# Carrying a destination's row along its run in layer 3, with layer 2's sums taken backwards

### What does this kernel compute?

```python
# layer 2: a sum over the edges of a destination
agg = segment_sum((x * norm_out[:, None])[src], dst, n) * norm_in[:, None]
x = layernorm(x + relu((x - agg) @ W2.T + b2))

# layer 3: four statistics of h over the edges of a destination, then a gated update
m = x @ W
h = concatenate([ew * m[dst], ew * m[src], ew * ea], -1) @ Wpre + bpre
mean, std = ...                      # from segment_sum of h and of h * h
mn, mx = segment_min(h, dst, n), segment_max(h, dst, n)
out = concatenate([m, scaled copies of (mean, mn, mx, std)], -1) @ Wpost + bpost
r, z, n_ = gates of (out @ Wih + bih) and (x @ Whh + bhh)
x = layernorm(x + (1 - z) * n_ + z * x)
```

### What was edited?

Layer 2 now takes its chunks from the last to the first and scans each backwards, with the start-of-run mask of the next edge (row R_NEXT of RW), so a run's sum stands on its first edge. The list I_DSTR points to a run's first place. Layer 3 loads the XH rows of a round with plain transfers and gathers no destination rows: after the transpose, VectorE forms (mask - 1) * row and a scan, mask * carried - that, which keeps the first row of a run along the run. What each round's scan begins with (x0) comes from one row for each chunk, gathered once at the start (hidx, hrow). The copy of the transposed destination rows on ScalarE is gone, the source lists are read from the other end, and the orders of steps on PE, ACT and DVE differ. The core of the diff:

```diff
+        def chunk2(i, g):
+
+            return (L2CH - 1 - g) - L2W * i
...
 # sync: layer 3's plain loads
             def src_rows(i):
                 if i < N3:
+                    M_pe.after(sp.wait_ge, "turn_x", i - GS)
                     M_pe.after(sp.wait_ge, "turn_s", i - GS)
+                    for g in G2:
+                        sp.dma_start(ends3[i % GS][0][:, :, C * g:C * (g + 1)],
+                                     rows_at(XH, L2W * i + g)).then_inc(r3_sem[i % GS], 16)
                     for g in G2:
                         sp.dma_start(ends3[i % GS][1][:, :, C * (1 - g):C * (2 - g)],
                                      rows_at(H3, L2W * i + g)).then_inc(r3_sem[i % GS], 16)
...
+            def packed_masks(i):
+                if i < N3:
+                    M_dve.after(sp.wait_ge, "hold", i - 1)
+                    for g, half in enumerate((H, U)):
+                        sp.dma_start(mkq[half, :], MK[0, (2 * i + g) * CH:(2 * i + g + 1) * CH].partition_broadcast(C)).then_inc(mq_sem, 16)
...
 # gpsimd
             for i in range(ROUNDS2):
                 for g in G2:
-                    c = L2W * i + g
-                    if not real2(i, g):
-                        continue
+                    c = chunk2(i, g)
...
                     for t in range(4):
-                        gather_all(xd[:, t, C * g:C * (g + 1)], XR, index(I_DSTR, c, t), g3_sem[i % GS])
-                        gather(xs[:, t, C * (1 - g):C * (2 - g)], XR, index(I_SRCF, c, t), g3_sem[i % GS], edge_bound)
+                        gather(xs[:, t, C * (1 - g):C * (2 - g)], XR, index(I_SRCF, L2CH - 1 - c, t), g3_sem[i % GS], edge_bound)
...
+            pool.wait_ge(s_hidx, 16)
+            for h in range(2):
+                gather_all(hrow[:, C * h:C * (h + 1)], XR, hidx[:, :], s_hrow)
...
 # vector
-                    scan(L2.dve.done("agg"), sc[0][U, g, :], mk[U, g, 0:CH], w2[g][6][U, :],
-                         sc[0][U, (g - 1) % L2W, CH - 1:CH], ALU.mult, ALU.add)
+                    scan(L2.dve.done("agg"), sc[0][U, g, ::-1], mk[U, g, CH - 1::-1], w2[g][6][U, ::-1],
+                         sc[0][U, (g - 1) % L2W, 0:1], ALU.mult, ALU.add)
...
+            def held(i):
+                if 0 <= i < N3:
+                    M_pe.after(dve.wait_ge, "turn_x", i)
+                    dve.wait_ge(mq_sem, 32 * (i + 1))
+                    self_("hold", i - 1)
+                    stt(M_dve.done("head", i), txt, mkq, 1.0, pa[0][0][:, :], ALU.subtract, ALU.mult)
+                    self_("head", i)
+                    M_pe.after(dve.wait_ge, "centre_x", i - 1)
+                    if i == 0:
+                        dve.wait_ge(s_x0, 2)
+                    scan(M_dve.done("hold", i), y3[0], mkq, txt, x0[:, i:i + 1], ALU.mult, ALU.subtract)
...
 # vector, order of layer 3
             def l3(r):
+                sums(0, r + 1)
+                means(0, r + 1)
                 sums(1, r + 1)
+                means(1, r + 1)
+                x_(1, r + 2)
                 scaled(r)
+                var_raw(0, r + 1)
                 update(r)
-                var_raw(0, r + 1)
-                x_(1, r + 2)
-                means(1, r + 1)
                 x_(0, r + 2)
+                var(0, r + 1)
+                var_raw(1, r + 1)
                 gated(r)
+                var(1, r + 1)
                 new(r)
-                var(0, r + 1)
                 hw(0, r + 2)
+                hw(1, r + 2)
                 extremes(0, r + 2)
-                hw(1, r + 2)
-                var_raw(1, r + 1)
-                var(1, r + 1)
+                held(r + 3)
                 x4(r)
-                sums(0, r + 2)
-                means(0, r + 2)
                 extremes(1, r + 2)
...
 # tensor
                 if 0 <= i < N3:
-                    M_act.after(pe.wait_ge, "y_" + "xs"[e], i)
+                    if e:
+                        M_act.after(pe.wait_ge, "y_s", i)
+                    else:
+                        M_dve.after(pe.wait_ge, "hold", i)
                     M_dve.after(pe.wait_ge, "x_" + "xs"[e], i - 1)
                     product(pa[e][1][:, :], [(center, y3[e])], M_pe.done("centre_" + "xs"[e], i))
...
 # tensor, order of layer 3
             def l3(r):
-                centre(1, r + 2)
+                gate_x(1, r)
                 gate_x(0, r)
-                gate_x(1, r)
+                var(1, r + 2)
                 var(0, r + 2)
                 scaled(r)
                 update(r)
-                var(1, r + 2)
                 new_h(r)
                 gate_u(0, r)
                 new_i(r)
...
                 centre4(r)
                 turn_ends(0, r + 3)
                 var4(r)
+                turn_ends(1, r + 3)
+                centre(1, r + 3)
                 centre(0, r + 3)
-                turn_ends(1, r + 3)
                 rows_out(r)
```

More of the change, by code:

```diff
@@ L78 @@
 L2ROWS = ROUNDS2 * L2W * CH
+L2CH = ROUNDS2 * L2W
 DROUNDS = N // NODES // DW
@@ L245, in gnn_kernel @@
         edge_col = sb("edge_col", [2, 2])
-        rowpos = sb("rowpos", [P, NCH, 4])
+        rowhead = sb("rowhead", [P, NCH, 4])
         nout_c = sb("nout_c", [P, NT])
@@ L251, in gnn_kernel @@
         run_back = sb("run_back", [P, 4])
-        RW = nc.dram_tensor("RW", (4, SN), F32, kind="Internal").ap()
-        R_NIN, R_RCNT, R_F2, R_NEG = range(4)
+        RW = nc.dram_tensor("RW", (5, SN), F32, kind="Internal").ap()
+        R_NIN, R_RCNT, R_F2, R_NEG, R_NEXT = range(5)
         EAT = nc.dram_tensor("EAT", (4, NCH * CH), F32, kind="Internal").ap()
@@ L277, in gnn_kernel @@
         s_rw = sem("s_rw")
-        s_rowpos = sem("s_rowpos")
+        s_rowhead = sem("s_rowhead")
         s_clear = sem("s_clear")
@@ L410, in gnn_kernel @@
         M_pe = Plan(sem("s_l3_pe"), N3, [
-            ("centre_s", 2), ("r_x", 0), ("z_x", 0), ("var_x", 2), ("p", 0), ("u", 0), ("var_s", 2), ("hn", 0),
-            ("r_u", 0), ("in", 0), ("z_u", 0), ("h_dst", 2), ("h", 2), ("centre4", 0), ("turn_x", 3), ("var4", 0), ("centre_x", 3),
-            ("turn_s", 3), ("out", 0)])
+            ("z_x", 0), ("r_x", 0), ("var_s", 2), ("var_x", 2), ("p", 0), ("u", 0), ("hn", 0), ("r_u", 0), ("in", 0),
+            ("z_u", 0), ("h_dst", 2), ("h", 2), ("centre4", 0), ("turn_x", 3), ("var4", 0), ("turn_s", 3), ("centre_s", 3),
+            ("centre_x", 3), ("out", 0)])
         M_act = Plan(sem("s_l3_act"), N3, [
-            ("lnvar1", 0), ("std0", 0), ("msq0", 1), ("std1", 0), ("ln_x", 2), ("rstd_x", 2), ("hsq1", 1), ("sq_s", 2),
-            ("ln_s", 2), ("rstd_s", 2), ("r", 0), ("msq1", 1), ("zg", 0), ("n", 0), ("lnvar0", 1), ("sq4", 0),
-            ("y_x", 3), ("ln4", 0), ("rstd4", 0), ("y_s", 3), ("hsq0", 2), ("sq_x", 3), ("out", 0)])
+            ("sq_x", 2), ("std0", 0), ("ln_s", 2), ("msq0", 1), ("rstd_s", 2), ("ln_x", 2), ("rstd_x", 2), ("msq1", 1),
+            ("r", 0), ("n", 0), ("zg", 0), ("lnvar1", 1), ("lnvar0", 1), ("sq4", 0), ("ln4", 0), ("y_s", 3), ("rstd4", 0),
+            ("hsq0", 2), ("std1", 1), ("out", 0), ("sq_s", 3), ("hsq1", 2)])
         M_dve = Plan(sem("s_l3_dve"), N3, [
[3 rows of a table removed]
[3 rows of a table added]
         GS = 3
@@ L429, in gnn_kernel @@
         f2_sem = sem("s_l3_f2")
+        mq_sem = sem("s_l3_mq")
+        HX = nc.dram_tensor("HX", (1, L2CH), U32, kind="Internal").ap()
+        s_hx = sem("s_hx")
+        s_hidx = sem("s_hidx")
+        s_hrow = sem("s_hrow")
+        s_x0_pe = sem("s_x0_pe")
+        s_x0 = sem("s_x0")
+        hidx = sb("hidx", [L2CH, 1], U32)
+        x0 = sb("x0", [P, N3])
         dn = sb("dn", [P, DW, 8, TW])
@@ L470, in gnn_kernel @@
         nin2 = [ear[2], negm[0][:, 0:CH]]
-        def real2(i, g):
-            return not isinstance(i, int) or 4 * (L2W * i + g) < NTV
+        def chunk2(i, g):
+            return (L2CH - 1 - g) - L2W * i
         DP = NODES // 8
@@ L487, in gnn_kernel @@
         minmax = [work[30:32], work[32:34]]
+        gat_flat = gat[:, :, :, :].rearrange("p a b c -> p (a b c)")
+        mkq, txt, hrow = gat_flat[:, 0:CH], gat_flat[:, CH:2 * CH], gat_flat[0:L2CH, 2 * CH:2 * CH + P]
         negp = flat(d1r)[:, 0:2 * CH]
@@ L676, in _ @@
             sp.wait_ge(s_rowa, 1)
-            for k, a in ((R_NIN, sf[1][:, 0, :]), (R_RCNT, sf[2][:, 0, :]), (R_F2, sf[2][:, 1, :]), (R_NEG, ksign[:, SK - 1, :])):
+            for k, a in ((R_NIN, sf[1][:, 0, :]), (R_RCNT, sf[2][:, 0, :]), (R_F2, sf[2][:, 1, :]), (R_NEG, ksign[:, SK - 1, :]),
+                         (R_NEXT, sf[4][:, 0, :])):
                 sp.dma_start(RW[k, :].rearrange("(p f) -> p f", p=P), a).then_inc(s_rw, 16)
@@ L680, in _ @@
             sp.wait_ge(s_idx, 8)
-            sp.wait_ge(s_rw, 64)
+            sp.dma_start(HX, idx[0:1, I_DSTR, 0:4 * L2CH:4]).then_inc(s_hx, 16)
+            sp.wait_ge(s_rw, 80)
+            sp.wait_ge(s_hx, 16)
+            sp.dma_start(hidx[:, :], HX.rearrange("a c -> c a")).then_inc(s_hidx, 16)
             def row_of(k, i, g):
```

(101 more changed lines are left out.)

### Where does the old version spend its time?

How to read it: one execution, slowest core, us unless ns; L and a number is a source line. 1 busy time by engine, 2 the same in 40 slices (tenths; PEclk the granted TensorE clock), 3 DMA queues, 4 the chain that set the end, 5 groups by cost and what they waited for, 6 DMA issues and landing times.

```text
span 4793.4 us, 43631 instructions
## 1 busy us (share of the span) xinstructions
PE 2651.1 (55%) x7624; PEld 1210.8 (25%) x7624; DVE 2586.3 (54%) x3979; ACT 2274.6 (47%) x4060; POOL 2673.8 (56%) x2573
## 2 busy tenths in 40 slices
PE   0344444544422222200787777887877876877776
PEld 0222231211111111100333333333333332323222
DVE  7677774333276555600565655566655643654554
ACT  0245552222233222300677777776777763655554
POOL 7778846777667777677321222212222207777775
PEclk9866665555555555555899999999999986988887
DMA  4344432222121112122122122222221213333331
GB/s 68 86 150 176 169 146 82 63 63 64 43 54 43 49 35 49 42 56 53 54 60 63 52 66 56 59 63 57 60 65 51 63 40 105 112 103 92 98 98 57
DMA packets 335414, 355.60 MB, mean 74 GB/s; under 512 B 204883, under 2 KB 221848, under 8 KB 335190
## 3 DMA queue, kind: packets, MB, share of 16 engines
q1 hardware_dynamic: 234946, 275.77, 18.7%
q0 software_dynamic: 81536, 78.21, 7.1%
q10 hardware_dynamic: 18836, 0.60, 0.3%
HBM read 254.59 MB, written 107.03 MB: 75 GB/s over the span
## 4 chain that ended last, share of the span: by engine, by line
PE 31%; POOL 21%; issue 17%; DVE 16%; ACT 10%; DMA 3%; ACTq 1%; DVEq 1%; SPq 0%; POOLq 0%
PE ps L1716 24%; POOL T L897 5%; POOL out L897 3%; POOL gat L888 3%; POOL d1x L888 3%; POOL d1x L892 3%; ACT ksign L2088 3%; POOL eca L888 3%; DVE sc L1071 3%; PE ps L1734 3%; DVE ksign L1059 2%; PE ps L1966 2%; DVE d1s L1086 1%; DVE d1o L1068 1%; DVE d1s L1115 1%
## 5 line engine op out<-in xcount | busy, mean ns | idle before, releaser
L888 POOL DMA_INDIRECT gat<-T,idx x588 | 591.3, 1006 | 1254.8 <-PE ps L1916 1056.6
L1716 PE MATMUL ps<-ksign,mats 128*128 128x512 f32 (+1 forms) x636 | 417.9, 756 | 141.9 <-DVE ksign L1068 99.0
L1740 PE MATMUL ps<-mats,ksign 64*128 64x64 f32 (+1 forms) x540 | 85.9, 305 | 736.9 <-DVE ksign L1059 736.9
L1059 DVE TENSOR_TENSOR ksign<-ps,ksign 128x512 f32<-128x512 f32 (+1 forms) x208 | 141.9, 688 | 605.1 <-ACT ksign L2088 604.0
L2088 ACT ACTIVATE ksign<-ps 128x512 f32<-128x512 f32 (+1 forms) x301 | 179.6, 597 | 519.6 <-PE ps L1716 279.2
L888 POOL DMA_INDIRECT sc<-in_x,idxo x288 | 325.7, 1131 | 88.8 <-issue 85.3
L1734 PE MATMUL ps<-mats,pk 128*128 128x128 f32 x536 | 118.6, 383 | 440.3 <-DVE pk L1059 241.5
L888 POOL DMA_INDIRECT d1x<-X,idx x196 | 206.4, 1053 | 182.7 <-DMA d1x<-H 123.2
L1740 PEld LDWEIGHTS ps<-mats,ksign 64*128 64x128 f32 (+1 forms) x540 | 63.4, 185 | 822.2 <-issue 618.2
L888 POOL DMA_INDIRECT eca<-M,idx x196 | 188.8, 963 | 126.0 <-issue 66.4
L897 POOL DMA_INDIRECT out<-ot,idx x196 | 206.8, 1055 | 87.0 <-issue 58.2
(11 more groups left out here) (454 smaller groups left out, 7439.2 us busy)
## 6 DMA issues: line engine op xcount, KB each, us to landing
mk<-MK SPq DMA_DIRECT2D x152, 256.0 KB, 3.5
T<-d1o SPq DMA_DIRECT2D x32, 805.7 KB
dn<-T SPq DMA_DIRECT2D x100, 257.8 KB
d1x<-in_x SPq DMA_DIRECT2D x32, 781.2 KB
out<-sc SPq DMA_DIRECT2D x100, 250.0 KB
M<-dn SPq DMA_DIRECT2D x51, 266.0 KB, 10.3
sc<-EAT SPq DMA_DIRECT2D x25, 512.0 KB
d1r<-RW SPq DMA_DIRECT2D x25, 512.0 KB, 3.8
```

The lines of the kernel that those rows point to most:

```text
L888: pool.indirect_dma_start(out=dest, out_offset=None, in_=table, in_offset=bass.IndirectOffsetOnAxis(ap=index, axis=0)).then_inc(done, 16)
L1059: dve.tensor_tensor(out_, a, b, op).then_inc(done, 1)
L1716: m = pe.matmul(dest, lhsT, rhs, start=(k == 0), stop=(k == len(parts) - 1))
L1740: m = pe.transpose(dest[:, rows * t:rows * (t + 1)], a[0:rows, blk[t]], ident[0:rows, 0:rows])
```

### How long did it take before?

| what | value |
|---|---|
| median of 3 runs (lowest to highest) | 4809.06 us (4806.28 to 4811.72) |
| the profiled execution: its own time / span in the trace | 4795.22 us / 4793.4 us |
| mean granted TensorE clock | 0.752 of full speed |
| busy share of the span: PE, DVE, ACT, POOL | 55%, 54%, 47%, 56% |
| indirect gathers and scatters (queue q0) | 81,536 packets, 78.21 MB |

### What happened to the run time?

New time over old: 0.9606, so faster.

The changed kernel takes 4620.72 us (median of 4 runs, 4617.23 to 4625.52), beside 4810.39 us (4 runs, 4806.28 to 4816.55) for the kernel before: a ratio of 0.9606, 95% interval 0.9591 to 0.962. That is 190 us less, where 162 us less was forecast.

What follows compares the result with a forecast made beforehand. GpSimd's queue was taken to bound layer 3's rounds at 32.9 us, and TensorE afterwards at 26.3 us; 6.6 us saved in each of about 24.5 rounds gave 4809 - 162 = 4647 us, 8 times in 10 between 4590 and 4715 us.

Steps and rivals of the forecast that it cites:

- Who sets the pace before: Layer 3's steady rounds: GpSimd's queue of 24 indirect transfers sets the pace, 1.37 us each, 32.9 us a round.
- The number of rounds: Layer 3: about 24.5 rounds, each taken to save 6.6 us.
- The stretch read for the rate: Layer 3, scatter batches of successive rounds beginning at 4316.77 to 4415.42 us, read as 32.9 us a round.
- The round after: Layer 3 after the change: about 26.3 us a round, from TensorE work of roughly 22.7 us at 0.85 to 0.87 busy.
- Its work of 24.5 us a round: TensorE in layer 3: busy 447.6 us over 18.2 rounds between 4100 and 4700 us, at a granted clock near 0.86.
- the rounds' term: Layer 3: 6.6 us saved in each of about 24.5 rounds, 162 us.
- TensorE becomes the limit: Layer 3 after the change: TensorE's unchanged work sets the round, above GpSimd's floor of about 21.9 us.
- The added work: VectorE gains 0.73 us and 1.28 us a round, making 19.4 us, under TensorE's; layer 2 gets gathers and a reversed scan.
- At most a few microseconds: Layer 2: 8 more gathers, a reversed scan and a few operations on sorted keys cost this much, GpSimd being mostly idle.

### Why was the prediction right, and where its sum was not?

**Who sets the pace before: right.** The prediction said that GpSimd's queue of indirect transfers, 24 a round at 1.37 us with issue, paces layer 3's steady rounds. With the 8 destination gathers a round put back alone the changed kernel took 4806.89 us, 1.0035 of the kernel before on the same chip (4788.61 us), and its middle rounds returned to 32 to 34 us. With them alone left out of the kernel before, in its old order, it took 4611.6 us, 0.9635 of it, and its rounds fell to 22.85 us. The main cause of the 190 us is therefore the queue time of the dropped gathers on GpSimd: 17 rounds fell from 32.76 to 22.93 us, 167 us. The Trainium skill, Perfetto Trace Analysis, What "DMA-bound" means, lists among the ways to be DMA-bound that the issuing engine's track is solid with DMA slices, a window that is descriptor generation and not data movement. The trace before agrees on the track, with the DMA engines only 0.34 busy while GpSimd shows no idle but 0.3 us of issue behind each transfer; what fills the window no run here shows.

**The number of rounds: too high.** The prediction let 24.5 rounds run at 32.9 us. Only 17 did, at 32.76 us; the first three and last four already took 23.3 us, because gathers run ahead at the start and only scatters remain at the end. The stretch read for the rate, 4300 to 4420 us, held no such round.

**The round after: too long.** 26.3 us was predicted from TensorE at a clock of 0.93 and 0.85 to 0.87 busy; it is 22.93 us, with TensorE 0.95 busy at 0.975. No row read ahead of the result shows that busy share: the stretches had 0.73 to 0.79, and their 0.85 to 0.87 is the clock. So 3.6 us a round were left for TensorE's waits, and 1.0 us was measured in a round of 22.4 us. Its work of 24.5 us a round was also read too high, over a stretch that held one faster round and parts of two more: in the 17 slow rounds TensorE was busy 407 us, 24.0 us a round at a granted clock of 0.85, and after 21.9 us.

**The two errors cancelled.** 24.5 x 6.6 us gave 162 us; the trace has 17 x (32.76 - 22.93) = 167 us in the slow rounds and 2 us in the others. That the rounds' term came this near is luck. Not in the sum at all was a run-up to the first output that is 23.0 us shorter (103.9 to 80.9 us, from layer 3's first gather). Leaving the destination gathers alone out of the kernel before shortened it to 89.9 us, and with them put back into the changed kernel it was still 92.2 us, so only a part of it is their queue time; what gives the rest was not tried.

**"TensorE becomes the limit": not shown.** In the chain of waits after it is TensorE for 0.9 of the time. But with 1.44 us a round of its products left out (and no source gathers) two rounds took 44.86 us as without that, and TensorE waited 1.45 us a round more for VectorE: a loop through ScalarE and VectorE is as long. That GpSimd is no longer the limit is shown: without the 8 source gathers a round the rounds stayed at 22.89 us. The Trainium skill, Perfetto Trace Analysis, Identifying the Most-Contended Engine, warns that the busy share of matmuls is no good measure of how close TensorE is to its roofline. No run here measures the roofline; what they show beside it is that at 0.95 busy less work bought nothing.

**The added work: right that it hides, too low on layer 2.** The kernel before with only its destination gathers left out has no such multiply (0.66 us) or scan (1.28 us) on VectorE and still has ScalarE's copy; its rounds took 22.85 us, beside 22.93 us after the whole change. "At most a few microseconds" for the rest was short: layer 3 starts 15.3 us later. Of it, 4.2 us are there at layer 2's first gather, 6.5 us come in the stretch of layer 2, whose steady rounds average 66.55 us and not 66.0 us, and 4.6 us pass from the start of the one-off gathers to the first regular one. With the gathers put back, everything else together cost about 17 us net (0.35%, 0.21 to 0.49%). Which part of layer 2's reversal costs the half microsecond a round was not tried.

### What carries over to other kernels?

When one queue paces a software-pipelined stage, count the rounds that it really paces: output times round by round show run-ahead at the start and drain at the end, and a rate from the middle must not be spread over them. The rounds at either end, where the queue has no work to be behind with, also show in advance what the stage does without it: here 22.3 to 24.1 us, almost exactly the round after. A new pace that sits at one engine's 0.95 busy can still be a tie with a loop across engines, so test it by taking work away before spending effort on that engine.

### What did the runs show of the hardware?

Gathers got dearer as the round got denser: from 4100 to 4450 us 1.07 us each before, 1.26 us after, 1.19 us in the old order without destination gathers; DMA engines were 0.34, 0.51 and 0.47 busy. With the destination gathers put back they cost 1.07 us (destination rows) and 1.13 us (source rows), at 0.38 to 0.40. The cause was not tried. With GpSimd's 16 transfers of the round after at that price, its track had no idle but issue from 4054 to 4505 us, and still the round stayed at 22.89 us when its eight gathers were left out.

TensorE's granted clock fell to a mean of 0.93 in some rounds, as in the three from 4301.9 to 4374.1 us, right behind rounds at 1.00 (its 2.4 GHz level) with 21.4 of 22.4 us busy; such a round took 24.0 to 24.1 us, 1.6 us more.
